# Row maxima turned on GpSimd's DMA queue, SyncE's transfers in another order, layer norm operations one to a slot

## The chip, the cores and the metric

One Trainium2 chip. The program runs on all 8 cores; the time is that of the slowest core, in microseconds (us) on the device, and the number to predict is the median over runs. Engines: TensorE (PE, its weight loads PEld), VectorE (DVE), ScalarE (ACT), GpSimd (POOL) and SyncE (SP), which here only issues DMAs.

## The reference, cut to what matters

```python
x = x + attn_a(layernorm(x))        # T 1024, E 128, 16 heads of 8; biases, relative position table
x = x + ffn(layernorm(x))           # ffn(t): layernorm(t + outs) * ln_g + ln_b, outs a routed attention
x = x + attn_b(layernorm(x))        # 16 heads, causal
x = x + ffn(layernorm(x))
# attn_a: softmax(q k^T / sqrt(8) + rel_emb[:, i - j]) v
# attn_b: softmax(q k^T / sqrt(8), causal) v, then out_proj
# layernorm: (x - mean) / sqrt(var + 1e-5)
```

Of `ffn` the kernel computes the layer norm with `ln_g` and `ln_b`, without `outs`. It computes attention A over one batch row's 1024 tokens on each core (all 16 heads), layer norms chunk by chunk, and attention B for the core's own quarter of the query rows. Four cores share a batch row; nothing passes between cores.

## The kernel before, in words

The 1024 tokens are 8 blocks of 128, in 4 chunks of 2 blocks (W = 256 columns). Heads come in 4 sets of 4. A **group** n is one (chunk, set of heads) pair, `place_of(n)`: groups 0 to 7 alternate chunks 0 and 1 for one set of heads after the other, groups 8 to 11 are chunk 2, 12 to 15 chunk 3. Each group has 16 **steps** (8 key blocks, 2 pairs of heads); one step is a **slot** of the program.

Attention A takes two passes. First `score` units: queries times keys, 128x512 on TensorE, of which VectorE takes row maxima (`use_score`, L1073; where the relative position table matters it adds `hankel` in the same operation, L1080). `combine` (L1091) reduces them to `mx`, 8 maxima for each query; POOL splits `mx` into three bf16 parts (`split_maxima`, L1262 to L1270); TensorE turns them into rows (unit `maxima`, L634), ScalarE copies them to `mx_rows` (`move_maxima`, L851). `turn_maxima` on SyncE stores these 6 KB to DRAM (`m_rows`, L470), waits for the landing, and loads them as three further rows of `q2` (L475, two DMAs). With them in place the second pass, `step` (L649), gives scores less their maximum straight away, keys on the partitions; `hankel_p` (L658) adds the position table for the first chunks' near blocks, ScalarE takes exp (L870), `weigh` (L676) multiplies by v, `empty` (L877) and `turn` (L686, L1103, L1276) bring the result back. A group's first step waits for `mx_loaded`, and the first far step of a set of heads for `hankel_p_loaded`.

The order is written out once, in `program()`: a tuple of items that every engine walks, each doing its own part. `extra` holds what is put between the steps, by slot: scores of groups n + 1 and n + 2 (one a slot), `combine` at slot 5 of the group before, `maxima` at slot 9, `turn` at slot 4. When a chunk's attention A is complete (`DONE`), its layer norms and attention B follow in slots given by `AT_STEP` and `B_FROM`: `ln_x`, `ln_keys`, `ln_done` on VectorE with the power -1/2 (`make_rstd`, L1245) and `add_shift` (L1286) on POOL, then `yT` and `kqv` on TensorE, `split` into three bf16 parts on POOL (L1295 to L1301), `kstore` and `kload` by SyncE, and `attend_b`. SyncE walks the same tuple: at every `maxima` it turns them and then issues the loads that later groups need (`load_k`, `load_q`, `load_bias` of `hankel`, `load_bias_parts` of `hankel_p`).

An engine carries out its own instructions in order, so an item whose wait is not yet satisfied holds all that stands behind it on that engine; SyncE's waits hold its later DMAs in the same way.

Of the kernel before, what the change touches and what calls it, by code (L numbers as in the profile page):

```python
# [112 lines left out]
def program():  # L113
# [32 lines left out]
    out += score_units(0) + [("combine", 0)] + ahead[:3] + [("maxima", 0), ("v",)] + ahead[3:]  # L146
# [15 lines left out]
    out += [(what, c) for what in ("ln_x", "ln_keys", "ln_done", "yT", "kqv", "split")]  # L162
# [68 lines left out]
def layers(nc, x_in, wq, bq, wk, bk, wv, bv, rel, in_projT, out_projT, ln_g, ln_b, own_in, mask_in, out):  # L231
    with ExitStack() as ctx:
# [171 lines left out]
        def _(sp):  # L404
# [62 lines left out]
            def turn_maxima(n):  # L467

                wait_taken(sp, ("maxima", n))
                sp.dma_start(m_rows[n].rearrange("a r p b t -> (a r p b) t"), mx_rows[n % 2][:, :])\  # L470
                  .then_inc(mx_stored, 16)
                sp.wait_ge(mx_stored, 16 * (n + 1))
                c, g = place_of(n)
                for r in range(2):
                    sp.dma_start(q2[64 * r + ROWS:64 * r + FULL_ROWS, 2 * g:2 * g + 2, W * c:W * (c + 1)],  # L475
                                 m_rows[n, :, r].rearrange("a p b t -> a p (b t)")).then_inc(mx_loaded, 16)

# [501 lines left out]
        def _(dve):  # L979
# [450 lines left out]
```

## Time and profile before

| | |
|---|---|
| median of 3 runs | 368.72 us (367.6 to 369.25) |
| the profiled execution | 365.95 us; its spans 356.7 to 363.2 us |
| core shown in the rows | core 2, span 363.2 us |
| TensorE busy | 310.1 us, 85% of the span |
| VectorE, ScalarE, GpSimd busy | 244.5, 213.0, 72.6 us |
| granted TensorE clock, mean of core 2 | 0.950 |

TensorE is the engine with most busy time, but its share is a mean: the span has a start (0 to 45 us) with projections and the first scores, 16 groups (45 to 316 us) and a tail (316 to 363 us) with the last chunk's layer norms and attention B. A busy time is read within one of these, and next to it which wait ended last. A profile's DMA issue row shows only the issue; when the data has landed is seen from the instruction that waits for it, or in the chain of waits as a piece called DMA.

### The profile page before, as it was taken

How to read it: one execution, taken by the hardware profiler on the slowest of the kernel's cores; microseconds unless marked ns; L12 is line 12 of the kernel's file. 1: busy time of each engine (PE TensorE's matmuls, PEld its weight loads, DVE VectorE, ACT ScalarE, POOL GpSimd, SP SyncE). 2: the span in 40 equal slices, each digit the busy share in tenths (PEclk: the TensorE clock that was granted, in tenths of full speed). 3: DMA queues.
4: the chain of work that ended last, by engine and by line, in shares of the span. 5: the costliest groups of instructions: out<-in, count | busy, mean ns of one | idle time of the engine just before them, and what ended most of it. 6: DMA issues, size and time to landing. Idle time of an engine off the chain costs nothing.

```text
span 363.1 us, 8308 instructions; the slowest of 8 cores (356.7 to 363.2 us)
## 1 busy us (share of the span) xinstructions
PE 310.1 (85%) x3221; PEld 133.3 (37%) x3221; DVE 244.5 (67%) x600; ACT 213.0 (59%) x427; POOL 72.6 (20%) x167
## 2 busy tenths in 40 slices
PE   5787679798989999999977997898898798897883
PEld 1431422232233333332434443333542344345661
DVE  6679573587688777869785788889669331422872
ACT  3450043466477576666765996687657889404860
POOL 6612035041810110103332210103041000110000
PEclk9995666989999999999989999999999999999997
DMA  6577498407434200000030300000012000000000
GB/s 125 105 244 153 130 214 182 137 3 141 104 119 137 84 0 27 2 22 3 2 88 2 82 11 7 1 3 3 2 38 55 5 3 2 5 0 2 2 2 4
DMA packets 21836, 20.44 MB, mean 56 GB/s; under 512 B 2402, under 2 KB 18482, under 8 KB 21798
## 3 DMA queue, kind: packets, MB, share of 16 engines
q1 hardware_dynamic: 21798, 19.93, 22.6%
q8 instruction: 25, 0.41, 0.5%
q14 instruction: 13, 0.11, 0.1%
HBM read 15.75 MB, written 4.17 MB: 55 GB/s over the span
## 4 chain that ended last, share of the span: by engine, by line
PE 40%; DVE 20%; issue 16%; DMA 12%; ACT 7%; POOL 4%; SPq 0%; POOLq 0%; ACTq 0%; DVEq 0%
DVE row_max L1073 11%; PE work L676 10%; DMA m_rows<-mx_rows 7%; PE work L649 6%; PE work L658 6%; PE work L627 4%; ACT probs L870 3%; DMA hankel_p<-rel_p_rows 3%; DVE work L1080 3%; DVE minus_bmax L1155 2%; PE work L792 2%; PE work L755 2%; DMA q<-m_rows 2%; PE work L767 1%; PE work L745 1%
## 5 line engine op out<-in xcount | busy, mean ns | idle before, releaser
L870 ACT ACTIVATE probs<-work 128x512 f32<-128x512 f32 x256 | 143.1, 601 | 70.8 <-PE work L658 35.5
L1073 DVE TENSOR_REDUCE row_max<-work 128x1 f32<-128x512 f32 (+1 forms) x240 | 143.3, 630 | 44.6 <-PE work L627 43.7
L627 PE MATMUL work<-k,q 48*128 48x512 bf16 x256 | 92.6, 408 | 4.2 <-DVE row_max L1073 2.3
L649 PE MATMUL work<-q,k 51*128 51x256 bf16 x512 | 86.3, 280 | 5.0 <-DMA q<-m_rows 4.9
L676 PE MATMUL work<-probs,v_aug 128*9 128x256 f32 x1024 | 82.3, 392 | 3.4 <-ACT outT L877 2.8
L649 PEld LDWEIGHTS work<-q,k 51*128 51x128 bf16 x512 | 27.1, 96 | 77.7 <-issue 37.6
L1155 DVE TENSOR_REDUCE minus_bmax<-work 128x1 f32<-128x256 f32 (+3 forms) x32 | 25.9, 816 | 19.9 <-PE work L746 15.6
L658 PE MATMUL work<-hankel_p,ident_b 128*128 128x512 bf16 (+1 forms) x144 | 35.9, 360 | 2.2 <-DMA hankel_p<-rel_p_rows 2.2
L1276 POOL TENSOR_TENSOR x<-x,att 128x64 f32<-128x64 f32 x16 | 5.1, 320 | 141.8 <-DVE att L1103 128.6
L1080 DVE CUSTOM_DVE_ANT_1 work<-work,hankel 128x512 f32<-128x512 f32 (+2 forms) x48 | 26.6, 560 | 9.0 <-PE work L627 9.0
L627 PEld LDWEIGHTS work<-k,q 48*128 48x128 bf16 x256 | 24.0, 95 | 16.4 <-DVE row_max L1073 7.0
L676 PEld LDWEIGHTS work<-probs,v_aug 128*9 128x9 f32 x1024 | 16.3, 88 | 32.8 <-ACT probs L870 17.1
L1245 POOL TENSOR_TENSOR rstd<-var_eps,minus_half 128x2 f32<-128x2 f32 (+2 forms) x14 | 10.3, 739 | 70.8 <-DVE var_eps L1004 60.8
L792 PE MATMUL work<-k2b 128*128 128x512 bf16 x71 | 18.8, 426 | 4.1 <-POOL k2b L1316 4.1
L940 ACT ACTIVATE xT<-work,minus_bmax 128x256 f32<-128x256 f32 (+3 forms) x16 | 12.7, 796 | 12.7 <-DVE minus_bmax L1155 12.7
L745 PE MATMUL work<-k2b,q2b 128*128 128x512 bf16 (+1 forms) x48 | 14.1, 349 | 5.8 <-ACT xT L940 2.4
L940 ACT ACTIVATE xT_keys<-work,minus_bmax 128x256 f32<-128x256 f32 (+3 forms) x16 | 12.8, 799 | 6.9 <-DVE minus_bmax L1155 6.6
L658 PEld LDWEIGHTS work<-hankel_p,ident_b 128*128 128x128 bf16 x144 | 10.4, 100 | 17.4 <-issue 11.1
L755 PE MATMUL work<-ident,xT_keys 128*128 128x128 f32 x80 | 11.9, 279 | 2.0 <-ACT xT L940 1.2
L755 PE MATMUL work<-ident,xT 128*128 128x128 f32 x80 | 11.9, 280 | 1.2 <-ACT xT L940 0.8
L792 PEld LDWEIGHTS work<-k2b 128*128 128x128 bf16 x71 | 7.5, 107 | 14.1 <-POOL k2b L1316 4.1
L851 ACT ACTIVATE mx_rows<-work 24x128 bf16<-24x128 f32 x16 | 4.1, 257 | 11.4 <-PE work L634 11.3
(142 smaller groups left out, 325.1 us busy)
## 6 DMA issues: line engine op xcount, KB each, us to landing
hankel_p<-rel_p_rows SPq DMA_DIRECT2D x4, 1536.0 KB, 13.0
hankel<-rel_f_rows SPq DMA_DIRECT2D x4, 1024.0 KB, 7.0
q<-q_rows SPq DMA_DIRECT2D x14, 96.0 KB, 2.2
k<-k_rows SPq DMA_DIRECT2D x6, 204.0 KB
k_rows<-parts SPq DMA_DIRECT2D x6, 192.0 KB
kb_rows<-kq_parts SPq DMA_DIRECT2D x18, 64.0 KB, 2.1
k2b<-kb_rows SPq DMA_DIRECT2D x6, 192.0 KB, 3.7
q_rows<-parts SPq DMA_DIRECT2D x6, 128.0 KB, 7.7
```

Of the source, the lines that this page charges most:

```text
L627: end(nc.tensor.matmul(ps[:, :], q2[rows, 2 * g + h // 2, q0:q0 + P], k2[rows, 2 * g + h // 2, HALF * kh:HALF * (kh + 1)], start=True, sto ...
L649: last = nc.tensor.matmul(dst[:, p], k2[rows, 2 * g + p, P * jb:P * (jb + 1)], q2[rows, 2 * g + p, W * c:W * (c + 1)], start=(p == 0), sto ...
L658: last = nc.tensor.matmul(dst[:, :, 0:P * blocks], ident_b[:, :], hankel_p[g % 2][:, r:GH:2, part, P * first:P * (first + blocks)], start= ...
L676: last = nc.tensor.matmul(acc[32 * h:32 * h + VW, 0:W], v_aug[:, jb, GH * g + h, :], probs[at % BUFS][:, r, W * p:W * (p + 1)], start=(jb ...
L745: nc.tensor.matmul(ps[:, k0:k1], q2b[c % 2][:, p, :], k2b[:, p, k0:k1], start=True, stop=True)
L755: last = nc.tensor.transpose(ps[:, P * jb:P * (jb + 1)], probs_b[p % 2][:, P * jb:P * (jb + 1)], ident[:, :])
L792: nc.tensor.matmul(ring[i % RING][:, :], zeros[:, 0:P], zeros[:, 0:HALF], start=True, stop=True)
L870: nc.scalar.activation(probs[at % BUFS][:, r, :], ring[s % RING][:, :], ACT.Exp).then_inc(exp_made, 1)
L940: nc.scalar.activation(probs_b[p % 2][:, 0:keys], ps_of(unit)[:, 0:keys], ACT.Exp, bias=minus_bmax[:, c % 2, p:p + 1]).then_inc(unit_moved, 1)
L1073: last = nc.vector.tensor_reduce(maxima[:, kh:kh + 1], ps[:, 0:near], AX.X, ALU.max)
L1080: last = nc.vector.tensor_tensor_reduce(out=far, in0=far, in1=bias, scale=1.0, scalar=LOWEST, op0=ALU.add, op1=ALU.max, accum_out=maxima[: ...
L1155: nc.vector.tensor_reduce(minus_bmax[:, c % 2, p:p + 1], ps_of(unit)[:, 0:W * (c + 1)], AX.X, ALU.max, negate=True).then_inc(bmax_made, 1)
```

## The change

1. `turn_maxima` leaves SyncE. `store_maxima` at the item `maxima` and `load_maxima` at a new item `mload`, two slots later, issue the same three DMAs from POOL. `later_constants` on POOL moves from behind `combine` to behind `mload`.
2. SyncE's other transfers in another order. `rel_p_rows` is stored ahead of the q0 rows and the first `hankel_p` loaded right behind them; the q1 rows are stored behind maxima 0; `load_k` and `load_q` for the third and fourth set of heads come two groups later, `load_bias_parts(1)` at step (1, 0, 1).
3. `ln_x`, `ln_keys` and `ln_done` become five items with parts, `LN_PARTS`: one 128x128 operation per slot, from slot 5 to 16 (before: three bursts at slots 7, 9 and 13). `yT` and all that follows stand two slots later, `B_FROM` too.

```diff
-AT_STEP = {"ln_x": 7, "ln_keys": 9, "ln_done": 13, "yT": 17, "kqv": 19, "split": 19, "kstore": 23, "qrows": 27,
-           "kload": 29}
-B_FROM, B_APART = (35, 51, 36), (1.1, 1.7, 1.02)
+AT_STEP = {"ln_x": 5, "ln_gain": 7, "ln_keys": 10, "ln_stats": 12, "ln_done": 15, "yT": 19, "kqv": 21, "split": 21,
+           "kstore": 25, "qrows": 29, "kload": 31}
+B_FROM, B_APART = (37, 53, 38), (1.1, 1.7, 1.02)
+LN_PARTS = {"ln_x": (0, 1), "ln_gain": (None, 0, 1), "ln_keys": (0, 1), "ln_stats": (0, 1, None),
+            "ln_done": (0, 1)}
...
             at(s0 + max(len(later) + 3, 6), ("maxima", n + 1))
+            at(s0 + max(len(later) + 5, 8), ("mload", n + 1))
...
-            at(s0 + slot | 1, (what, c))
+            if what in LN_PARTS:
+                for i, part in enumerate(LN_PARTS[what]):
+                    at(s0 + slot + i, (what, c, part))
+            else:
+                at(s0 + slot | 1, (what, c))
...
             store_rows("k", ("k0", "k1"), 1, slice(0, T))
-            store_rows("q0", ("q0",), 1, PIECES["q0"])
             sp.wait_ge(rel_split, 2)
             sp.dma_start(rel_p_rows, rel_p[:, :, :]).then_inc(rel_p_stored, 16)
+            store_rows("q0", ("q0",), 1, PIECES["q0"])
+            sp.wait_ge(rel_p_stored, 16)
+            load_bias_parts(0)
             sp.wait_ge(ones_stored, 16)
             load_k(1)
             load_q(1, "q0", rows_loaded[1])
             load_bias(1)
-            store_rows("q1", ("q1",), 0, PIECES["q1"])
             for what, *args in PROGRAM:
                 if what == "maxima":
                     n = args[0]
-                    turn_maxima(n)
+                    wait_taken(sp, ("maxima", n))
                     if n == 0:
-                        sp.wait_ge(rel_p_stored, 16)
-                        load_bias_parts(0)
-                    if n in (0, 2):
-                        load_k(n // 2 + 2)
-                        load_q(n // 2 + 2, "q0", rows_loaded[n // 2 + 2])
+                        store_rows("q1", ("q1",), 0, PIECES["q1"])
+                    elif n in (2, 4):
+                        load_k(n // 2 + 1)
+                        load_q(n // 2 + 1, "q0", rows_loaded[n // 2 + 1])
                     elif n in (1, 3):
                         load_bias(n // 2 + 2)
-                    elif n < 2 * GROUPS:
+                    if GROUPS <= n < 2 * GROUPS:
                         load_q(n - GROUPS, "q1", later_loaded[n - GROUPS])
-                    if n == 0:
-                        load_bias_parts(1)
-                elif what == "step" and args in ([2, 0, 1], [4, 0, 1]):
+                elif what == "step" and args in ([1, 0, 1], [2, 0, 1], [4, 0, 1]):
                     load_bias_parts(args[0] // 2 + 1)
...
+            def ln_keys(c, i):
+
+                if i == 0:
+                    dve.wait_ge(rstd_made, chunk_norm[0])
+                    dve.wait_ge(shifted, c + 1)
+                    wait_own()
+                ins = nc.vector.scalar_tensor_tensor(block(c, i), w[:, i], rstd[:, i:i + 1], xs[:, i], ALU.mult, ALU.add)
...
+            def store_maxima(n):
+
+                wait_taken(pool, ("maxima", n))
+                pool.dma_start(m_rows[n].rearrange("a r p b t -> (a r p b) t"), mx_rows[n % 2][:, :])\
+                    .then_inc(mx_stored, 16)
+
+            def load_maxima(n):
+
+                pool.wait_ge(mx_stored, 16 * (n + 1))
+                c, g = place_of(n)
+                for r in range(2):
+                    pool.dma_start(q2[64 * r + ROWS:64 * r + FULL_ROWS, 2 * g:2 * g + 2, W * c:W * (c + 1)],
+                                   m_rows[n, :, r].rearrange("a p b t -> a p (b t)")).then_inc(mx_loaded, 16)
...
+                elif what == "maxima":
+                    store_maxima(*args)
+                elif what == "mload":
+                    load_maxima(*args)
                     later_constants(*args)
```

Where this moves instructions, at three places.

SyncE's queue from the q0 rows to the fourth `hankel`-sized load, before (`parts` are the bf16 parts of k and q, `mx_rows` the maxima):

```order
L432 DMA q_rows<-parts 12x8x512 x6
L508 DMA rel_p_rows<-rel_p 16x1920
L438 DMA k<-k_rows 51x2x1024 x2
L446 DMA q<-q_rows 48x2x512 x2
L454 DMA hankel<-rel_f_rows 128x4x512
L432 DMA q_rows<-parts 16x8x512 x6
L470 DMA m_rows<-mx_rows 24x128
L475 DMA q<-m_rows 3x2x256 x2
L463 DMA hankel_p<-rel_p_rows 128x12x512
L438 DMA k<-k_rows 51x2x1024 x2
L446 DMA q<-q_rows 48x2x512 x2
L463 DMA hankel_p<-rel_p_rows 128x12x512
```

and in the change:

```order
L505 DMA rel_p_rows<-rel_p 16x1920
L441 DMA q_rows<-parts 12x8x512 x6
L472 DMA hankel_p<-rel_p_rows 128x12x512
L447 DMA k<-k_rows 51x2x1024 x2
L455 DMA q<-q_rows 48x2x512 x2
L463 DMA hankel<-rel_f_rows 128x4x512
L441 DMA q_rows<-parts 16x8x512 x6
L463 DMA hankel<-rel_f_rows 128x4x512
L472 DMA hankel_p<-rel_p_rows 128x12x512
L447 DMA k<-k_rows 51x2x1024 x2
L455 DMA q<-q_rows 48x2x512 x2
```

The first `hankel_p` went from the ninth row to ahead of the first k, the maxima's rows are gone, and the second k stands behind the second `hankel_p`.

POOL in group 8, between the sums of groups 7 and 8 (`kq_parts` is chunk 0's `split`, `xs` chunk 1's shifted x), before:

```order
L1295 CAST kq_parts<-kq_f 128x320
L1297 TENSOR_TENSOR kq_rest<-kq_f,kq_parts 128x320
L1299 CAST kq_parts<-kq_rest 128x320
L1301 TENSOR_TENSOR kq_parts<-kq_rest,kq_parts 128x320
L1276 TENSOR_TENSOR x<-x,att 128x2x32
L1262 TENSOR_SCALAR mx_parts<-mx 128x8
L1264 TENSOR_TENSOR mx_rest<-mx,mx_parts 128x8
L1266 TENSOR_SCALAR mx_parts<-mx_rest 128x8
L1268 TENSOR_TENSOR mx_rest<-mx_rest,mx_parts 128x8
L1270 TENSOR_SCALAR mx_parts<-mx_rest 128x8
L1245 TENSOR_TENSOR rstd<-var_eps,minus_half 128x2
L1286 TENSOR_TENSOR xs<-x,shift 128x256
```

and in the change:

```order
L1310 TENSOR_SCALAR mx_parts<-mx_rest 128x8
L1349 CAST kq_parts<-kq_f 128x320
L1351 TENSOR_TENSOR kq_rest<-kq_f,kq_parts 128x320
L1353 CAST kq_parts<-kq_rest 128x320
L1355 TENSOR_TENSOR kq_parts<-kq_rest,kq_parts 128x320
L1285 TENSOR_TENSOR rstd<-var_eps,minus_half 128x2
L1340 TENSOR_TENSOR xs<-x,shift 128x256
L1315 DMA m_rows<-mx_rows 24x128
L1323 DMA q<-m_rows 3x2x256 x2
L1285 TENSOR_TENSOR rstd<-var_eps,minus_half 128x2
```

The parts of the keys moved from ahead of the maxima's parts to between them and the maxima's store.

VectorE in the same group, chunk 1's layer norms, before:

```order
L1073 TENSOR_REDUCE row_max<-work 128x1 x2
L994 BN_STATS stats<-x 128x6 x2
L998 BN_AGGR mean_var<-stats 128x2 x2
L1004 TENSOR_SCALAR var_eps<-mean_var 128x2
L1116 SCALAR_TENSOR_TENSOR w<-x,mean_var,gain 128x128 x2
L1073 TENSOR_REDUCE row_max<-work 128x1 x2
L1127 SCALAR_TENSOR_TENSOR x<-w,rstd,xs 128x128 x2
L994 BN_STATS stats<-x 128x6 x2
L998 BN_AGGR mean_var<-stats 128x2 x2
L1007 TENSOR_SCALAR var_eps<-mean_var 128x2
L1073 TENSOR_REDUCE row_max<-work 128x1 x4
```

and in the change:

```order
L1111 BN_STATS stats<-x 128x6
L1069 TENSOR_REDUCE row_max<-work 128x1
L1111 BN_STATS stats<-x 128x6
L1069 TENSOR_REDUCE row_max<-work 128x1
L1119 BN_AGGR mean_var<-stats 128x2 x2
L1125 TENSOR_SCALAR var_eps<-mean_var 128x2
L1069 TENSOR_REDUCE row_max<-work 128x1
L1141 SCALAR_TENSOR_TENSOR w<-x,mean_var,gain 128x128
L1069 TENSOR_REDUCE row_max<-work 128x1
L1141 SCALAR_TENSOR_TENSOR w<-x,mean_var,gain 128x128
L1069 TENSOR_REDUCE row_max<-work 128x1
```

A row maximum now stands between any two of the layer norm's operations.

## Rows read from the trace of the kernel before

**Rows 1.** Windows by group: length, busy PE, PEld, DVE, ACT, POOL; clock, DMA, GB/s

```profile
45.33:69.86 24.53, 19.85 (x129) 5.61 (x130) 11.72 (x30) 9.16 (x17) 8.09 (x9) 0.75 0.71 163
69.86:85.87 16.01, 15.28 (x128) 4.66 (x129) 11.69 (x35) 9.32 (x18) 4.26 (x18) 0.79 0.18 56
85.87:101.72 15.85, 15.59 (x140) 5.07 (x141) 11.46 (x31) 9.39 (x18) 8.80 (x9) 1.00 0.63 142
101.72:115.32 13.60, 12.39 (x131) 4.29 (x128) 11.38 (x35) 9.45 (x19) 1.42 (x6) 1.00 0.31 91
...
174.32:189.74 15.42, 13.52 (x161) 6.43 (x159) 12.78 (x34) 11.41 (x26) 5.95 (x13) 1.00 0.12 31
...
224.17:240.48 16.31, 14.51 (x173) 5.83 (x169) 14.89 (x29) 12.60 (x26) 2.03 (x7) 1.00 0.02 5
```

**Rows 2.** Chain that ended last, 30 to 86 us: start us, length us, what

```profile
36.60 6.46 DMA m_rows<-mx_rows
...
43.69 10.09 DMA hankel_p<-rel_p_rows
...
56.49 10.61 DMA m_rows<-mx_rows
...
79.35 3.31 DMA m_rows<-mx_rows
```

**Rows 3.** Timeline of SyncE's issues: start us, us of issuing, line, transfer

```profile
26.22 0.51 SPq L508 DMA_DIRECT2D rel_p_rows<-rel_p  x1
...
109.06 0.30 SPq L470 DMA_DIRECT2D m_rows<-mx_rows  x1
110.33 0.55 SPq L475 DMA_DIRECT2D q<-m_rows  x2
...
186.18 0.55 SPq L470 DMA_DIRECT2D m_rows<-mx_rows  x1
...
271.98 1.30 SPq L470 DMA_DIRECT2D m_rows<-mx_rows  x1
274.32 0.56 SPq L475 DMA_DIRECT2D q<-m_rows  x2
```

**Rows 4.** Timeline of TensorE at group starts and table matmuls; in brackets idle before, releaser

```profile
45.33 0.39 PE L649 MATMUL work<-q,k 51*128 51x256 bf16 x1 [1.70 <-DMA q<-m_rows]
...
51.61 0.27 PE L649 MATMUL work<-q,k 51*128 51x256 bf16 x1
53.83 0.56 PE L658 MATMUL work<-hankel_p,ident_b 128*128 128x256 bf16 x3 [1.95 <-DMA hankel_p<-rel_p_rows]
...
69.86 0.28 PE L649 MATMUL work<-q,k 51*128 51x256 bf16 x1 [2.73 <-DMA q<-m_rows]
...
91.36 0.50 PE L658 MATMUL work<-hankel_p,ident_b 128*128 128x256 bf16 x3
...
276.07 0.28 PE L649 MATMUL work<-q,k 51*128 51x256 bf16 x1 [0.18 <-DMA q<-m_rows]
```

**Rows 5.** Busy times in the window behind group 1's first wait

```profile
71.00:78.00 7.00, 6.96 (x52) 1.94 (x49) 5.33 (x18) 3.94 (x8) 2.24 (x10) 0.51 0.21 78
```

**Rows 6.** Timeline of POOL in group 8

```profile
179.62 0.45 POOL L1295 CAST kq_parts<-kq_f 128x320 bf16<-128x320 f32 x1 [8.07 <-ACT vB L898]
...
182.58 0.24 POOL L1262 TENSOR_SCALAR mx_parts<-mx 128x8 bf16<-128x8 f32 x1
...
183.99 0.73 POOL L1245 TENSOR_TENSOR rstd<-var_eps,minus_half 128x2 f32<-128x2 f32 x1
184.69 0.73 POOL L1286 TENSOR_TENSOR xs<-x,shift 128x256 f32<-128x256 f32 x1
```

**Rows 7.** Timelines of VectorE and ScalarE: the last maximum of group 9, the copy of group 11

```profile
181.35 0.17 DVE L1091 TENSOR_REDUCE mx<-row_max 128x8 f32<-128x16 f32 x1
...
218.60 0.25 ACT L851 ACTIVATE mx_rows<-work 24x128 bf16<-24x128 f32 x1
```

**Rows 8.** The page's DMA issues: count, KB each, median us to landing

```profile
hankel_p<-rel_p_rows SPq DMA_DIRECT2D x4, 1536.0 KB, 13.0
hankel<-rel_f_rows SPq DMA_DIRECT2D x4, 1024.0 KB, 7.0
```

More of the change, by code:

```diff
@@ L145, in program @@
     ahead = score_units(1)[:EARLY]
-    out += score_units(0) + [("combine", 0)] + ahead[:3] + [("maxima", 0), ("v",)] + ahead[3:]
+    out += score_units(0) + [("combine", 0)] + ahead[:3] + [("maxima", 0), ("mload", 0), ("v",)] + ahead[3:]
     behind = []
@@ L161, in program @@
     out += [("turn", NG - 1)] + rest + [("warm", 42)]
-    out += [(what, c) for what in ("ln_x", "ln_keys", "ln_done", "yT", "kqv", "split")]
+    out += [(what, c, part) for what in ("ln_x", "ln_gain", "ln_keys", "ln_stats", "ln_done") for part in LN_PARTS[what]]
+    out += [(what, c) for what in ("yT", "kqv", "split")]
     out += [("warm", 10), ("qrows", c), ("krows", c, 0)]
@@ L465, in load_bias_parts @@
                                      [[1, P], [RPAD, 3 * GH], [1, FAR * P]])).then_inc(hankel_p_loaded[g % 2], 16)
[L467 to L476, printed above, removed]
             def store_kb(c):
@@ L1120, in ln_keys, with block, statistics, spread @@
-            def ln_keys(c):
-                dve.wait_ge(rstd_made, chunk_norm[0])
-                dve.wait_ge(shifted, c + 1)
+            def block(c, i):
+                return x[:, CB * c + i]
+            def statistics(c, i):
+                ins = nc.vector.bn_stats(stats[:, i, :], block(c, i))
+                if i == CB - 1:
+                    then_own(ins)
+            def spread(twice):
                 wait_own()
-                for i, t in enumerate(blocks(c)):
-                    last = nc.vector.scalar_tensor_tensor(x[:, t], w[:, i], rstd[:, i:i + 1], xs[:, i], ALU.mult, ALU.add)
+                for i in range(CB):
+                    last = nc.vector.bn_aggr(mean_var[:, i, :], stats[:, i, :])
@@ L1128, in ln_keys @@
                 then_own(last)
                 wait_own()
-                chunk_norm[0] = variances([x[:, t] for t in blocks(c)], P)
-            def ln_done(c):
-                normalise(chunk_norm[0], [(x[:, t], y[:, t]) for t in blocks(c)], P).then_inc(keys_normed, 1)
+                norms[0] += 1
+                chunk_norm[0] = norms[0]
+                if twice:
+                    nc.vector.tensor_scalar(var_eps[:, 0:CB], mean_var[:, 0:CB, 1], 1.0 + EPS, EPS * EPS, ALU.mult,
+                                            ALU.add).then_inc(var_made, 1)
+                else:
+                    nc.vector.tensor_scalar(var_eps[:, 0:CB], mean_var[:, 0:CB, 1], EPS, None, ALU.add)\
+                      .then_inc(var_made, 1)
@@ new lines, in ln_x, with ln_gain @@
+            def ln_x(c, i):
+                if i == 0:
+                    dve.wait_ge(attended, DONE[c])
+                statistics(c, i)
+            def ln_gain(c, i):
+                if i == 0:
+                    dve.wait_ge(b_loaded, 16 * 6)
+                ins = nc.vector.scalar_tensor_tensor(w[:, i], block(c, i), mean_var[:, i, 0:1], gain[:, :],
+                                                     ALU.subtract, ALU.mult)
+                if i == CB - 1:
+                    then_own(ins)
@@ L1135, in cut_kq, with ln_done @@
+            def ln_done(c, i):
+                if i == 0:
+                    dve.wait_ge(rstd_made, chunk_norm[0])
+                ins = nc.vector.tensor_scalar(y[:, CB * c + i], block(c, i), mean_var[:, i, 0:1], rstd[:, i:i + 1],
+                                              ALU.subtract, ALU.mult)
+                if i == CB - 1:
+                    ins.then_inc(keys_normed, 1)
             def cut_kq(c):
@@ L1224, in _ @@
                         cut_kq(item[1])
-                elif what in ("combine", "ln_x", "ln_keys", "ln_done", "ln_out", "ln_out_done"):
-                    {"combine": combine, "ln_x": ln_x, "ln_keys": ln_keys, "ln_done": ln_done,
-                     "ln_out": ln_out, "ln_out_done": ln_out_done}[what](item[1])
+                elif what in ("ln_gain", "ln_stats") and item[2] is None:
+                    spread(what == "ln_gain")
+                elif what in LN_PARTS:
+                    {"ln_x": ln_x, "ln_gain": ln_gain, "ln_keys": ln_keys, "ln_stats": ln_stats,
+                     "ln_done": ln_done}[what](item[1], item[2])
+                elif what in ("combine", "ln_out", "ln_out_done"):
+                    {"combine": combine, "ln_out": ln_out, "ln_out_done": ln_out_done}[what](item[1])
         @block.gpsimd
@@ L1381, in _ @@
                     remain(*args)
-                elif what == "ln_x":
+                elif what == "ln_gain" and args[1] is None:
                     make_rstd(P, CB)
-                    add_shift(*args)
-                elif what == "ln_keys":
+                    add_shift(args[0])
+                elif what == "ln_stats" and args[1] is None:
                     make_rstd(P, CB)
```

15 lines of the change are left out of this document (7 added, 8 removed).

## The prediction

> **What bounds the kernel now.** I read the windows by head group first. A group is the 16 `step` items of one (chunk, four heads) pair; I count groups 0 to 15, and a slot is one step. From group 3 on TensorE hardly waits: 12.39 us busy of 13.60 in group 3, 15.59 of 15.85 in group 2, at a granted clock of 1.00 [rows 1]. The first two groups are different: group 0 holds 24.53 us for the same work as group 2, group 1 holds 16.01 us for the same work as group 3, at mean clocks of 0.75 and 0.79. So the excess lies between 45 and 86 us.
>
> Then the chain of waits for that stretch, which tells what it is [rows 2]: transfers of a few KB. The row maxima of a group go through DRAM (`m_rows`) to be turned. The store takes 6.46, 10.61 and 3.31 us for groups 0, 1 and 2, and the load of a 1536 KB table (`hankel_p`) is in the chain for 10.09 us. Nothing in a 6 KB store asks for 10 us: SyncE's queue for group 4, with nothing ahead of it, has the store issued at 109.06 and the load that waits for it at 110.33 [rows 3], 1.27 us. The long ones stand behind big tables in SyncE's one queue. TensorE's own rows give the price at the end that matters [rows 4]: it idles 1.70 us ahead of group 0, 1.95 ahead of the first `hankel_p` matmul, 2.73 ahead of group 1. Each stall is also followed by a lower clock: 71 to 78 us runs at 0.51, the 1.2 GHz level, with TensorE busy 6.96 of 7.00 us [rows 5].
>
> **Part 1, SyncE's order and the queue: what goes.** The table of group 0 (`load_bias_parts(0)`) is now issued ahead of the next heads' k and q, right behind the q0 rows, so at about 27 us (the place where `rel_p_rows` stood, 26.22 [rows 3]) instead of 43.69, and is needed at about 50. Its 10.09 us [rows 2] leave 13 us of room, so the 1.95 us wait goes. What is late next: k, q and `hankel` of heads 4 to 7, pushed back by those 10 us; scores first read them in slot 6 of group 0, about 49 us. Their issues follow within some 4 us, and 1536 KB ahead of them cost the 10 us of the row: they land by about 45, so I cost that at nothing; the cover is 4 us. The q1 stores, six DMAs, move behind maxima 0 and no longer stand ahead of it.
>
> The maxima's store and loads go out on POOL's queue. TensorE reaches step 0 at 45.33 - 1.70 = 43.63 us; the copy to `mx_rows` ends at 36.60, when its store is issued [rows 2], so 7.0 us are there. The gain is 1.70 us.
> Group 0 then: the first eight steps as before, 45.33 to the last step ahead of the table at 51.61 + 0.27 = 51.88, 6.55 us (still at the low level for most of it). The second half without stall, as group 2 runs it: 91.36 to 101.72, 10.36 us [rows 4, 1]. Group 1 as group 3, 13.60; group 2 stays 15.85. Sum 46.36 against the 24.53 + 16.01 + 15.85 = 56.39 of before: 10.03 us less. **Part 1 gives 1.70 + 10.03 = 11.7 us**, about half of it waits and half the clock that follows them.
>
> **Part 2, what POOL's queue costs.** No DMA is issued by POOL in the trace. Call P the time from the end of the copy to the landing. On SyncE's empty queue it is 1.27 for the store plus 1.75 for the two loads (issued 274.32, step begins 276.07 [rows 3, 4]), 3.0 us. Lower bound: P = 3.0. Upper bound: the worst rows of a loaded queue, 6.46 for the store alone and more, or about 8. POOL is an engine whose smallest job of arithmetic, two numbers a partition, takes 0.73 us [rows 6]; I take 0.7 us for each of three issues that follow one another, **P = 5.1**. That is nearer the low end, because the loads are small and the queue is POOL's alone.
> How long a group can wait is read from the copy to its first step. Group 4: 109.06 to 115.32, 6.3 us, and groups 2, 6 and 8 are like it. Group 11: 218.85 to 224.17, 5.3 us, and 12 is like it [rows 1, 3, 7]. The others have more room, as they end on the longer steps or carry more work. At 5.1 none of these stalls.
> Two groups do. At the place shown, POOL now makes the three parts of chunk 0's keys (`split`) ahead of maxima 9's store. VectorE's maximum ends at 181.52 [rows 7]; POOL's five small operations take 1.4, the parts 2.7 (179.62 to the x addition before 182.58), `rstd` and `xs` 1.43 more [rows 6]: store at 187.1, landed at 192.2, and group 9 wants to begin at 189.74: 2.5 us. In SyncE's order it went out at 186.18, held by six key stores [rows 3], so one wait takes the other's place. Group 14 is alike: SyncE's store stood at 271.98; POOL is free about then, 271.98 + 5.1 = 277.1 against 276.07: 1.0 us. Group 10 is of this kind with room left. **Part 2 costs 3.5 us**; bounds 0.5 (P = 3.0) to 21 (P = 8, worked below).
>
> **Part 3, the layer norm in single items.** No VectorE work is added: the same two statistics, aggregates and two pairs of 128x128 operations for each chunk, with a score's row maximum between them, as the order shows. Group 8, which has chunk 1's, has TensorE idle 15.42 - 13.52 = 1.90 us [rows 1]; groups 7 and 12 are of this kind. The burst only delays rows that VectorE owes anyway, and chunk steps start two slots earlier and end two later. The new aggregate stands one slot ahead of the operation that needs POOL's `rstd`, 0.73 us, covered by one row maximum. Bounds: a gain of 3 (half of the idle time of all three), a loss of 1 (that wait, three times). I take a **gain of 1.0**. Attention B starts two slots later everywhere and still ends inside group 15; the last chunk's tail has the same instructions, so 0.
>
> **Part 4, the clock after the new stall.** Group 9's 2.5 us is close to the 2.73 us ahead of group 1, after which group 1 took 16.01 - 13.60 = 2.4 us too long [rows 1, 4, 5]. Half of that, as these groups also wait for ScalarE and VectorE: **cost 1.2**; bounds 0 and 4.8.
>
> **Sum:** -11.7 + 3.5 - 1.0 + 1.2 = -8.0 us. The profiled execution took 365.95 us (span 363.2 in the rows of its slowest core), so 358.0 by that one. It lies 2.8 below the median of the three runs, 368.72; the same 8.0 from the median is **360.7 us**.
>
> Here the Trainium skill has a rule against the change. The rows show POOL's small operation at 0.24 us while VectorE is busy [rows 6]; that says nothing yet of its DMAs. The page "SBUF — State Buffer", in its part on who interferes with whom, says that a DMA issued from GpSimd has its descriptors written by GpSimd's own cores, which are locked out while VectorE runs an operation in a two-port mode, and gives about 3.1 us against 0.62 for one such transfer. By that rule the third rival below would hold. VectorE's operations are here nearly all reductions out of PSUM, so I give it a small chance.
> The other way, the page "DMA: Bandwidth & Descriptors" (latency table) has about 1 us to the first byte from GpSimd and 0.6 from SyncE; an estimate from it would put P near 4 and the sum some 1.5 us lower than mine.
>
> **The rivals.**
> *The small transfers don't get past the big ones.* Both queues end in the same DMA engines. SyncE issues `hankel` and `hankel_p` (1024 and 1536 KB [rows 8]) on the same semaphore as maxima 1's store. For it: the store of before took 10.61 us in such company. Against it: that one stood in the same queue. Store 10.6 and load 2.4 from about 53 us would begin group 1 at 66 instead of 60.5: 5.5 us and 2.0 of clock back. -8.0 + 7.5 = -0.5, 368.2 us. By the arbitration section of the same DMA page, an engine goes round its queues packet by packet, which speaks against this.
> *P near 6.* Groups 11 and 12 then stall 0.7 each, group 9 3.4, group 14 1.9, with clock 2.4 and 0.5 for part 3: -11.7 + 6.7 + 2.4 - 0.5 = -3.1, 365.6 us.
> *Slower: P near 8.* POOL needs about 1.7 us for each issue because its core shares a path with VectorE or because each DMA is made by software. Then groups 2, 4, 6, 8 stall 1.7 each (6.8), 11 and 12 2.7 each (5.4), 9 5.4, 14 3.9: 21.5. -11.7 + 21.5 - 1.0 + 1.2 = +10.0, 378.7 us. It decides from P = 6.7, where the stalls are 11.
> *Better.* P = 3.5 leaves one stall of 0.9, no clock is lost, and part 3 gives 2.5: -13.3, 355.4 us.
> *The change does not do what it says:* excluded in the main, as the order shows all 48 maxima DMAs on POOL and none on SyncE.
>
> **How the numbers follow.** Forecast 0.45, better 0.12, P near 6 0.19, not past the big ones 0.09, slower 0.15. Under 0.5% (1.8 us) a measurement of this kernel can't tell from no change. Faster by more: 0.45 + 0.12 + most of 0.19 = 0.74; within: 0.10; slower: 0.16. The range goes from 353.5, the better case with 2 us for part 3 at its good end and the chip's own spread, to 370, past P near 6 and the case of the big transfers. It leaves out the slow case, 0.15, and little else.
>
> **What would show it.** Right: no wait for `hankel_p` and no wait for `q<-m_rows` ahead of groups 1 and 2; clock 1.0 from about 50 us; group 3 begins near 90 us (before 101.72); short waits ahead of groups 9 and 14 alone. Part 2 is mis-sized if waits for `q<-m_rows` stand ahead of 11, 12 or the even groups: P is then over 5.3 or 6.3. Part 1 is wrong if group 1 still begins after a wait of several us, or if VectorE or TensorE waits for `k`, `q` or `hankel` in group 0. Part 3 is wrong if VectorE waits for `rstd` at `ln_done`. The prediction as a whole fails if waits of over 11 us in total come with the POOL queue.

## The result and the profile after

The changed kernel takes 397.03 us (median of 4 runs, 396.08 to 398.48) beside 368.99 us for the one before on the same chip: a ratio of 1.077, 95% interval 1.073 to 1.082. Forecast were 360.7 us and a range to 370. It is 28 us slower.

The profiled execution took 396.9 us, its slowest core 394.1. The windows of that core by head group answer to [rows 1]; the columns are the same, and a group's window ends with the wait ahead of the next one.

```profile
49.17:72.19 23.02, 16.76 (x129) 5.27 (x130) 11.22 (x29) 9.17 (x17) 7.68 (x10) 0.87 0.52 116
72.19:96.31 24.12, 16.08 (x129) 4.81 (x129) 11.78 (x35) 9.54 (x18) 8.16 (x24) 0.71 0.36 90
96.31:118.86 22.55, 19.51 (x139) 5.64 (x139) 11.98 (x31) 9.77 (x18) 4.62 (x10) 0.80 0.25 51
118.86:141.65 22.79, 15.16 (x127) 4.65 (x128) 11.81 (x35) 9.55 (x18) 9.07 (x12) 0.80 0.35 97
141.65:159.25 17.60, 17.60 (x140) 5.41 (x141) 11.70 (x31) 9.62 (x18) 3.13 (x9) 0.88 0.08 24
```

Groups 0 to 3 hold 92.48 us, against 24.53 + 16.01 + 15.85 + 13.60 = 69.99 before: 22.5 of the 30.9 us by which the two spans differ. TensorE's busy time in them went from 63.11 to 67.51 us, so 4.4 us are a lower clock (0.71 to 0.87), and the other 18.1 are idle. Group 0 begins 3.8 us later (45.33 to 49.17), and everything from group 4 on takes 4.6 us more. Group 5 (159.25 to 172.85) is already as group 3 was before: 13.60 us at 1.00.

The chain of waits of the same stretch (start us, length us, what) names the idle time:

```profile
36.63 6.97 DMA m_rows<-mx_rows
...
44.49 4.64 DMA q<-m_rows
...
57.56 8.35 DMA m_rows<-mx_rows
...
66.76 5.39 DMA q<-m_rows
...
82.75 6.46 DMA m_rows<-mx_rows
...
107.45 8.52 DMA m_rows<-mx_rows
...
128.46 6.58 DMA m_rows<-mx_rows
```

It is the trip of the row maxima again, store and load, and in each of the first five groups. The wait table has it as the one large entry of TensorE (us in total, times, longest):

```profile
PE work L645 <- DMA q<-m_rows: 34.3, 8, 8.0
```

Now SyncE's timeline beside it (start us, us of issuing, transfers):

```profile
57.30 0.38 SPq L463 DMA_DIRECT2D hankel<-rel_f_rows  x1
57.72 0.51 SPq L472 DMA_DIRECT2D hankel_p<-rel_p_rows  x1
82.49 0.74 SPq L447 DMA_DIRECT2D k<-k_rows  x2
...
107.18 0.38 SPq L463 DMA_DIRECT2D hankel<-rel_f_rows  x1
128.19 0.74 SPq L447 DMA_DIRECT2D k<-k_rows  x2
```

POOL's stores of maxima 1 to 4 go out at 57.56, 82.75, 107.45 and 128.46, each within 0.3 us of something big from SyncE. Both wait for the same copy. The store of maxima 0, at 36.63, has another company: `hankel` of heads 4 to 7, which the new order issues at 33.28, and the q1 stores, from 36.35 on. Before, SyncE could not do that: in one queue its program issued the tables only when the loads of the maxima had been issued (maxima 1: 67.12 then 67.72). Two questions to the DMA view, the first on the stretch 107 to 108 us, the second on 279 to 283, where SyncE moves nothing (KB each, median us from issue to landing):

```profile
hankel<-rel_f_rows SPq DMA_DIRECT2D x1, 1024.0 KB, 8.6
m_rows<-mx_rows POOLq DMA_DIRECT2D x1, 6.0 KB, 8.5
...
q<-m_rows POOLq DMA_DIRECT2D x2, 3.0 KB, 1.8
m_rows<-mx_rows POOLq DMA_DIRECT2D x1, 6.0 KB, 1.8
```

A 6 KB store lands with the table that was issued 0.27 us ahead of it, 8.5 and 8.6 us; alone it takes 1.8.

The same view counts packets, the pieces that the DMA engines move, by queue (q1 is SyncE's; q0 is POOL's, as it is the only one that moves anything while a store of POOL is alone). Three stretches: 107.45 to 114.25, from the issue of maxima 3's store; 114.25 to 116, which ends as it lands; and 82.75 to 85, behind the issue of maxima 2's store, beside k and q (packets, MB, share of 16 engines):

```profile
q1 hardware_dynamic: 428, 0.88, 65.9%
...
q0 software_dynamic: 32, 0.01, 1.8%
...
q0 software_dynamic: 26, 0.00, 1.3%
```

A store has 32 packets. Beside the table none of them moves for 6.8 us, in which 428 of the table's 528 do, and all 32 go in the last stretch. In the quiet store at 279.86 they go between 281.0 and 281.3. So it is the data that stands behind the table, and not only the signal that it has landed: the landing follows the last packet by about half a microsecond in both cases. Beside k and q, 26 of the 32 go in the first 2.3 us, and the last six between 87.5 and 89.

The page of this kernel has nothing left of the waits for `hankel_p`: that part did what was forecast.

### The profile page after: what moved, and what is told of

Read it like the earlier page. It is cut to its first block, busy times and chain, and to the rows that moved or that the text cites. A ratio compares the mean times of both kernels' runs of the same rounds, so it can differ in the third digit from the quotient of the medians.

```text
span 394.0 us, 8323 instructions; the slowest of 8 cores (387.6 to 394.1 us)
## 1 busy us (share of the span) xinstructions
PE 316.9 (80%) x3221; PEld 135.2 (34%) x3221; DVE 246.5 (63%) x600; ACT 214.0 (54%) x427; POOL 100.7 (26%) x215
## 4 chain that ended last, share of the span: by engine, by line
PE 37%; DVE 18%; DMA 17%; issue 15%; POOL 6%; ACT 5%; POOLq 0%; ACTq 0%; DVEq 0%
DVE row_max L1069 10%; DMA m_rows<-mx_rows 10%; PE work L672 10%; DMA q<-m_rows 7%; PE work L645 7%; PE work L623 4%; PE work L654 4%; DVE minus_bmax L1191 2%; ACT probs L866 2%; PE work L751 2%; PE work L788 2%; DVE work L1076 2%; POOL k2b L1413 1%; POOL q L1323 1%; PE work L763 1%
## 5 line engine op out<-in xcount | busy, mean ns | idle before, releaser
L1069 DVE TENSOR_REDUCE row_max<-work 128x1 f32<-128x512 f32 (+1 forms) x240 | 145.5, 631 | 76.1 <-PE work L623 75.3
L645 PE MATMUL work<-q,k 51*128 51x256 bf16 x512 | 89.9, 291 | 32.7 <-DMA q<-m_rows 30.0
L623 PE MATMUL work<-k,q 48*128 48x512 bf16 x256 | 95.8, 424 | 4.3 <-DVE row_max L1069 1.4
L672 PE MATMUL work<-probs,v_aug 128*9 128x256 f32 x1024 | 85.4, 405 | 1.9 <-ACT outT L873 1.3
L654 PE MATMUL work<-hankel_p,ident_b 128*128 128x512 bf16 (+1 forms) x144 | 34.8, 352 | 0.0
L1323 POOL DMA_DIRECT2D q<-m_rows x32 | 18.0, 565 | 54.1 <-DMA m_rows<-mx_rows 53.8
L623 PEld LDWEIGHTS work<-k,q 48*128 48x128 bf16 x256 | 24.5, 97 | 18.1 <-DVE row_max L1069 5.2
L1315 POOL DMA_DIRECT2D m_rows<-mx_rows x16 | 10.1, 632 | 22.2 <-ACT mx_rows L847 18.6
L654 PEld LDWEIGHTS work<-hankel_p,ident_b 128*128 128x128 bf16 x144 | 10.3, 98 | 14.6 <-issue 10.6
```

Source lines behind the costliest of these rows:

```text
L623: end(nc.tensor.matmul(ps[:, :], q2[rows, 2 * g + h // 2, q0:q0 + P], k2[rows, 2 * g + h // 2, HALF * kh:HALF * (kh + 1)], start=True, sto ...
L645: last = nc.tensor.matmul(dst[:, p], k2[rows, 2 * g + p, P * jb:P * (jb + 1)], q2[rows, 2 * g + p, W * c:W * (c + 1)], start=(p == 0), sto ...
L654: last = nc.tensor.matmul(dst[:, :, 0:P * blocks], ident_b[:, :], hankel_p[g % 2][:, r:GH:2, part, P * first:P * (first + blocks)], start= ...
L672: last = nc.tensor.matmul(acc[32 * h:32 * h + VW, 0:W], v_aug[:, jb, GH * g + h, :], probs[at % BUFS][:, r, W * p:W * (p + 1)], start=(jb ...
L1069: last = nc.vector.tensor_reduce(maxima[:, kh:kh + 1], ps[:, 0:near], AX.X, ALU.max)
L1323: pool.dma_start(q2[64 * r + ROWS:64 * r + FULL_ROWS, 2 * g:2 * g + 2, W * c:W * (c + 1)], m_rows[n, :, r].rearrange("a p b t -> a p (b t) ...
```

## The experiments

Three theories. **Company**: maxima and big transfers are now in two queues, most of them start on the same event, and they meet in the DMA engines, where the small one waits. **Own slowness**: a DMA of POOL is slow in itself. **Order**: SyncE's new order brings something too late. All ratios are to the kernel before, with 95% intervals.

**Each part of the change by itself.** Three kernels are the one before with a single part of the change.

*The queue alone*: `turn_maxima` leaves SyncE, and POOL gets `store_maxima` and `load_maxima` as in the change.

> Before, with the maxima's store and loads on POOL's queue and nothing else of the change. Collision theory: SyncE's tables, k and q now start with POOL's store instead of behind its landing, so groups 1 to 4 wait again: 385 to 400 us. Own-slowness theory: the same time, but with the landing late in every group, 7 and 10 to 13 too. Order theory: no loss of this kind, 365 to 373 us. My blind terms for this part alone: +3.5 and 1.2 for the clock, about 373 us.

388.86 us, ratio 1.053 (1.047 to 1.059). TensorE's wait table:

```profile
PE work L639 <- DMA q<-m_rows: 23.2, 6, 8.3
```

Four of the six waits stand ahead of groups 0 to 3 (8.33, 2.63, 7.63 and 2.17 us), the other two ahead of groups 9 and 14, and none ahead of groups 7 and 10 to 13, where own slowness wanted them too.

*The order alone*: the new order of SyncE's transfers, the maxima still on its queue.

> Before, with SyncE's transfers in the new order, the maxima still on SyncE's queue. Collision and own-slowness theories: the new order is sound, the tables start behind the landing of the maxima, about 360 to 366 us (my blind Part 1 was -11.7 with the queue's own 1.70 in it). Order theory: k and q of heads 8 to 15 come an item pair later and the tables late, 380 us or more.

384.57 us, ratio 1.043 (1.039 to 1.047). I had not expected this one. Wait table, and the windows of groups 2 and 4:

```profile
PE work L625 <- DMA q<-q_rows: 11.5, 2, 5.8
PE work L647 <- DMA q<-m_rows: 8.0, 2, 7.5
```

```profile
82.63:108.41 25.78, 19.77 (x140) 5.53 (x141) 11.64 (x31) 9.39 (x18) 8.79 (x9) 0.74 0.51 127
...
122.01:148.52 26.51, 20.49 (x143) 5.53 (x140) 11.64 (x31) 9.54 (x19) 1.41 (x6) 0.74 0.40 99
```

Group 2 begins at 82.63, 3.2 us ahead of before. Then groups 2 and 4 take 10 us each too much, of which 5.8 and 5.7 are waits of a score's matmul for q and k, and the rest is the clock (0.74) after them. SyncE's timeline in this kernel:

```profile
35.13 0.43 SPq L454 DMA_DIRECT2D hankel<-rel_f_rows  x1
36.64 3.00 SPq L470 DMA_DIRECT2D m_rows<-mx_rows  x1
49.44 0.61 SPq L475 DMA_DIRECT2D q<-m_rows  x2
...
79.97 0.82 SPq L438 DMA_DIRECT2D k<-k_rows  x2
```

The k of heads 8 to 11 is issued at 79.97; the trace of before has it at 44.11. The change moves it from behind maxima 0 to behind maxima 2, and the first scores that read it stand in group 2. The first three rows show a second thing: maxima 0's store is issued 1.5 us behind `hankel` of heads 4 to 7, and its loads go out 12.8 us later.

*The layer norm alone*: the single items and their slots.

> Before, with the layer norm in single items and its later slots alone. Blind forecast: -1.0 us (bounds -3 and +1), so 366 to 370 us. If the 135.1 us that groups 7 to 15 take after, in spite of 3.7 us of waits that before did not have, are this part's work, it is 365 us.

369.23 us, ratio 1.003 (1.000 to 1.006): between nothing and 2.4 us slower. The trace has one wait that the kernel before has not, 2.4 us of TensorE for attention B's keys (`k2b<-kb_rows`); no run tells whether that is this part's cost.

**Company or own slowness.**

*SyncE's loads behind the landing*, in the kernel after:

```diff
-                    wait_taken(sp, ("maxima", n))
+                    sp.wait_ge(mx_loaded, 32 * (n + 1))
```

> After, but SyncE issues what it hangs on a `maxima` item only once the turned maxima have landed (mx_loaded), and not on the same event as POOL's store. Collision theory (POOL's store and loads wait in each DMA engine for its share of SyncE's 512 to 1536 KB issued with them): the waits for q<-m_rows ahead of groups 1 to 4 shrink from 3 to 8 us to under 1 each, 360 to 372 us. Own-slowness theory (a DMA of POOL is slow in itself while VectorE works): the waits stay at 3 to 8 us, 390 us or more. Order theory (k, q and tables come too late in SyncE's new order): they come later still, so 395 us or more, with waits at step and weigh for k, q and the tables.

405.77 us, ratio 1.096 (1.090 to 1.103). The time missed what the company theory said by 34 us. The wait table shows why:

```profile
PE work L623 <- DMA q<-q_rows: 14.4, 2, 8.1
PE work L645 <- DMA q<-m_rows: 13.1, 5, 6.0
PE work L741 <- DMA k2b<-kb_rows: 10.0, 2, 5.4
```

The waits for the maxima fell from 34.3 to 13.1 us, as that theory wants. But k and q, late already, came later still, and attention B's keys, which SyncE stores, were held by the new wait too. One repair uncovered the other fault and made a third. So the same edit was put where neither can happen, into the queue alone (before's order):

> As the queue alone, in before's order, but SyncE issues its loads only once the turned maxima have landed, as the one queue made it do. Collision theory (maxima and tables that start together share the DMA engines, and the small one waits): the waits ahead of groups 2 and 3 shrink from 7.6 and 2.2 us to under 2 together, group 5 begins before 137 us (146.8 for the queue alone, 131.2 before), 370 to 378 us. Own-slowness theory (POOL's DMA is slow in itself): no change, 386 us or more.

374.48 us, ratio 1.016 (1.011 to 1.020), 14.4 us less than the queue alone. Its wait table:

```profile
PE work L648 <- DMA hankel_p<-rel_p_rows: 4.2, 1, 4.2
PE work L639 <- DMA q<-m_rows: 3.5, 3, 1.7
```

Company it is, for 14 of the queue's 20 us. The 5.8 us left are what POOL's queue costs together with this experiment's own wait: the longer trip, and `hankel_p`, which now goes out behind the landing of the maxima (44.48 us) and not behind the issue of their loads (43.69 before), and is waited for 4.2 us instead of 1.9.

*The tables in four pieces*, in the kernel after (the same for `hankel_p`):

```diff
-                sp.dma_start(hankel[g % 2][:, :, :, :], ...)
+                for h in range(GH):
+                    sp.dma_start(hankel[g % 2][:, h, :, :], ...)
```

> After, with each table loaded in four transfers, one per head, 256 and 384 KB instead of 1024 and 1536. If a DMA engine finishes its share of one transfer before it turns to the other queue, maxima 1's store (issued 57.56, landed 65.91) now waits behind a quarter: landed by 61 or so, the waits ahead of groups 1, 3 shrink from 6.3 and 3.1 us to 1 or 2, 385 to 392 us (groups 2 and 4, beside k and q, and the late k and q remain). If it takes its queues in turn by packets and is only shared, or works off SyncE's queue whole, nothing changes: 395 to 399 us.

390.04 us, ratio 1.060 (1.053 to 1.067). The DMA view of 102.4 to 102.9 us, where the first piece goes out with maxima 3's store:

```profile
hankel<-rel_f_rows SPq DMA_DIRECT2D x1, 256.0 KB, 3.1
m_rows<-mx_rows POOLq DMA_DIRECT2D x1, 6.0 KB, 3.0
```

The store again lands with what was issued just ahead of it, now after 3.0 us and not 8.5, although three more pieces follow; the wait ahead of group 3 is gone. With maxima 1, whose store meets eight pieces, it took 7.1 us for 8.35, and the wait only went from 6.26 to 5.14. So the pieces gave 7 us, most of it where only one table is in flight.

*No tables after the first ones*, in the kernel after: SyncE's loads of `hankel` from heads 8 on and of `hankel_p` from heads 4 on are left out, the first tables serve all heads, and so the biases are others.

> After, without SyncE's loads of hankel for heads 8 to 15 and of hankel_p for heads 4 to 15 (the first tables are used for all heads, so the biases are not the reference's); k and q are loaded as in after. Collision theory: the waits for q<-m_rows ahead of groups 1 and 3, beside the tables, go from 6.3 and 3.1 us to under 0.5, those ahead of groups 2 and 4, beside k and q, stay at some us; 380 to 388 us. Own-slowness theory: all four waits stay, 394 us or more.

378.16 us, ratio 1.027 (1.022 to 1.032). Groups 1 and 3 wait for nothing, groups 2 and 4 still 3.4 and 4.2 us. The DMA view of 95 to 96 us, maxima 3's store, and of 74 to 76 us, maxima 2's:

```profile
m_rows<-mx_rows POOLq DMA_DIRECT2D x1, 6.0 KB, 1.7
...
k<-k_rows SPq DMA_DIRECT2D x2, 204.0 KB
q<-q_rows SPq DMA_DIRECT2D x2, 96.0 KB
m_rows<-mx_rows POOLq DMA_DIRECT2D x1, 6.0 KB, 5.7
```

So the store of maxima 3 takes 8.5 us beside a table of 1024 KB, 3.0 beside a piece of 256, and 1.7 alone. Own slowness is out.

**The order, mended.** The order alone, with k and q of heads 8 to 15 where before has them:

```diff
-                    elif n in (2, 4):
-                        load_k(n // 2 + 1)
-                        load_q(n // 2 + 1, "q0", rows_loaded[n // 2 + 1])
+                    if n in (0, 2):
+                        load_k(n // 2 + 2)
+                        load_q(n // 2 + 2, "q0", rows_loaded[n // 2 + 2])
```

> As the order alone (maxima on SyncE's queue), but k and q of heads 8 to 15 are loaded again behind maxima 0 and 2, where before has them, and not behind maxima 2 and 4. Order alone stood 3.2 us ahead of before at group 2's start (82.63 against 85.87) and lost 9.9 and 10.6 us in groups 2 and 4, with 11.5 us of waits for q<-q_rows. Theory A (the loss of the new order is the k and q that come too late): those waits go, 362 to 368 us. Theory B (the loss is the tables' new places, which crowd the queue whatever k and q do): 378 us or more.

365.43 us, ratio 0.992 (0.989 to 0.994). The windows of its groups 0 to 2:

```profile
50.76:66.74 15.98, 15.98 (x129) 5.18 (x130) 11.21 (x29) 9.01 (x17) 8.07 (x9) 0.89 0.36 101
66.74:82.68 15.94, 12.47 (x131) 4.30 (x128) 11.38 (x35) 9.61 (x19) 4.23 (x18) 1.00 0.64 157
82.68:98.52 15.84, 15.57 (x139) 5.07 (x140) 11.46 (x31) 9.40 (x18) 8.79 (x9) 1.00 0.61 147
```

The late k and q cost 19 us; without them the new order is worth 3.

**Both repairs in the whole change.** The kernel after, with k and q moved back and SyncE's loads behind the landing:

> After (POOL's queue, the new order, the layer norm in single items) with its two suspected costs taken away together: k and q of heads 8 to 15 behind maxima 0 and 2 as before has them, and SyncE's loads behind the landing of the maxima. If the late k and q and the company in the DMA engines are all of the loss, the 28 us go but for what POOL's slower queue costs by itself (6 us in the repaired queue alone), and the new order's 3 us come back: 366 to 374 us. If something else of the change costs (the layer norm's slots beside POOL's issues, say), 380 us or more.

383.31 us, ratio 1.039 (1.034 to 1.044): outside what I expected. The first half was mended (group 5 began at 132.47 and not at 159.25), but the window of group 9 reads

```profile
191.91:215.64 23.73, 18.89 (x192) 9.60 (x193) 13.46 (x28) 14.03 (x34) 6.39 (x14) 0.86 0.16 38
```

against 18.15 us after, and group 14 takes 24.44 against 18.72. The repair's own wait did that (TensorE waits 3.56 and 3.40 us in them for `k2b`, attention B's keys, which SyncE stores and loads), so it was limited to the groups that load tables, k and q:

```diff
-                    sp.wait_ge(mx_loaded, 32 * (n + 1))
+                    if n < 2 * GROUPS:
+                        sp.wait_ge(mx_loaded, 32 * (n + 1))
+                    else:
+                        wait_taken(sp, ("maxima", n))
```

> As e9_both_repaired, but SyncE waits for the landing of the maxima only for the first eight groups, in which it loads tables, k and q; from maxima 8 on it waits for the copy alone, as after. In e9_both_repaired groups 9 and 14 took 23.7 and 24.4 us against 18.2 and 18.7 after: SyncE's wait held attention B's key stores too (issued 191.92 and 284.86), and TensorE waited 7.0 us for k2b. Theory (late k and q and the company in the DMA engines are the whole loss, the rest of e9 was this wait of the experiment): 383.3 less 11, 370 to 375 us. If the layer norm's slots or POOL's issues cost in the later groups: 379 us or more.

374.36 us, ratio 1.016 (1.010 to 1.020). The two repairs take back 22.5 of the 28 us. What is left is as many microseconds as in the queue alone with SyncE's loads behind the landing (374.48), but they are not the same ones. There TensorE waited 3.5 us for the maxima; here it is 14.4 us, most of it in two places:

```profile
49.00 0.39 PE L648 MATMUL work<-q,k 51*128 51x256 bf16 x1 [5.71 <-DMA q<-m_rows]
...
83.99 0.28 PE L648 MATMUL work<-q,k 51*128 51x256 bf16 x1 [4.05 <-DMA q<-m_rows]
```

The store of maxima 0 (36.53) still meets `hankel` of heads 4 to 7, issued at 34.22 by the new order, and takes 7.35 us; that of maxima 2 (73.87) goes out 7 us behind two tables and takes 5.8. A wait for the landing of the last maxima does not keep the next ones from meeting what it let go. So company is not wholly repaired here, and the new order's 3 us did not come back.

**A version that beats both.** The order with k and q back, and `hankel` of heads 4 to 7 behind maxima 0:

> As e5_order_k_back, but hankel of heads 4 to 7 is loaded behind maxima 0 and not ahead of it. In e5_order_k_back maxima 0's store took 12.4 us (36.62 to 48.99) behind that table and TensorE idled 7.1 us ahead of group 0. Theory (one queue in order: the small store waits for all that is ahead of it): store landed by 40, group 0 begins at 44 instead of 50.8 with under 0.5 us of idle, 357 to 361 us. Rival (VectorE then waits for hankel in group 0, which lands about 50 when it is wanted about 50): the gain is given back there, 363 to 366 us.

Ratio 0.992 (0.986 to 0.998), no better than without that edit. The time is the rival's, the mechanism is not: VectorE's wait table has no wait for `hankel`. Nor did the theory hold: the store of maxima 0 now stood behind `hankel_p`, k and q without `hankel`, and still took 6.33 us (37.99 to 44.32), and TensorE waited 3.11 us ahead of group 0. Group 0 began at 48.13 us instead of 50.76, and group 3 at 100.26 instead of 98.52. What gave it back stands in the wait table and in the window of group 2, which took 15.84 us at 1.00 without the edit:

```profile
PE work L647 <- DMA q<-m_rows: 6.4, 3, 3.1
...
81.61:100.26 18.65, 18.39 (x140) 5.42 (x141) 11.84 (x31) 9.40 (x18) 8.79 (x9) 0.82 0.66 165
```

Group 2 has almost no idle time, but a clock of 0.82. Then the other tables spread as well, so that little is in the queue when maxima come:

```diff
+                    if n in (0, 3):
+                        load_k(2 + n // 3)
+                        load_q(2 + n // 3, "q0", rows_loaded[2 + n // 3])
+                    elif n in (2, 4, 6):
+                        load_bias_parts(n // 2)
```

> As e10_hankel1_behind, with the other tables spread so that nothing big is in the queue when maxima come: hankel_p of heads 4, 8, 12 on behind maxima 2, 4, 6, k and q of heads 12 to 15 behind maxima 3. In e5_order_k_back maxima 1, 2 and 3's stores took 4.3, 5.3 and 6.1 us and group 2 waited 2.3 us. Theory: all stores 1.3 to 3 us, no wait for q<-m_rows over 0.5 us from group 0 on, 354 to 359 us. Rival (hankel_p now lands after it is wanted, in the second half of groups 2, 4 and 6): waits for hankel_p of some us each, 360 us or more.

361.55 us, ratio 0.982 (0.977 to 0.986): the fastest of all, 7 us below before, though 2.6 above what I expected. Its chain shows what the spreading reached and what not:

```profile
35.63 8.95 DMA m_rows<-mx_rows
...
55.03 7.76 DMA m_rows<-mx_rows
...
73.43 3.12 DMA m_rows<-mx_rows
```

From maxima 2 on the stores are short (3.1 us, and 2.7 for the one at 103.37). The first two still stand behind a table, k and q in one queue, and TensorE waits 3.6 and 1.8 us ahead of groups 0 and 1.

## Why the prediction was wrong

**Part 1, inside the groups: near, once the rest is mended.** It put groups 0, 1 and 2 at 16.90, 13.60 and 15.85 us, 10.0 less than before. The order with k and q back has 15.98, 15.94 (2.28 of it a wait) and 15.84: 8.6 less. In the change as it stands they took 23.02, 24.12 and 22.55.

**Part 1, the 1.70 us ahead of group 0: wrong in sign.** I wrote that k, q and `hankel` of heads 4 to 7 land by about 45, and that only the first scores of group 0 needed them. After, `hankel` is issued at 33.28 us and takes 14.8, to 48.1. More is wrong than 3 us of lateness: the maxima's store, at 36.6, was the first thing it would hold. Group 0 begins at 49.17 after, at 51.17 with the order alone and at 50.76 with the order and k and q back, for the forecast 43.63. In the mended order this term is -5.4 us and not +1.7, and 8.6 - 5.4 = 3.2 is the 3.1 us measured.

**Part 1, what is late next: the step that failed first.** I followed one step that was pushed back, k and q of heads 4 to 7, and not the other that the diff moves outright, k and q of heads 8 to 15, by two groups. Alone it costs 19 us (384.57 to 365.43). Nothing was needed for it but the place where the scores of group 4 begin.

**Part 2, P in quiet: near; that the queue is POOL's alone: the step that failed for the queue.** I took 5.1 us from copy to landing; with nothing else under way it is 4.7 to 4.9. The way there was partly luck: the 0.7 us for an issue came from POOL's `rstd`, an operation of another kind, while other small operations in the same rows take 0.24; an issue takes 0.64 and 0.56. The rows are POOL's timeline at maxima 13, which TensorE then did not wait for, and TensorE's at groups 9 and 14:

```profile
279.86 0.64 POOL L1315 DMA_DIRECT2D m_rows<-mx_rows  x1 [0.72 <-ACT outT_b L952]
281.95 1.12 POOL L1323 DMA_DIRECT2D q<-m_rows  x2 [1.45 <-DMA m_rows<-mx_rows]
```

```profile
218.88 0.28 PE L645 MATMUL work<-q,k 51*128 51x256 bf16 x1 [1.10 <-DMA q<-m_rows]
...
305.42 0.28 PE L645 MATMUL work<-q,k 51*128 51x256 bf16 x1 [2.45 <-DMA q<-m_rows]
```

The two stalls forecast, 2.5 and 1.0 us, are 1.10 and 2.45. That the sums agree (3.5 and 3.55) is luck. Group 9 is as I described it: POOL makes the keys' parts, `rstd` and `xs` until 214.3, and the store goes out at 214.26. Group 14's store is not late, it has company: attention B's key stores go out at 298.68, 0.13 us ahead of it, it takes 3.3 us, and P is 6.9; group 10 is like it, with P 6.4 and a stall of 0.19. Ahead of groups 0 to 4 P is between 11 and 15 us, beyond the upper bound of 8. I took 5.1 because "the queue is POOL's alone"; the DMA engines behind it are not.

**The rival that came true** was "the small transfers don't get past the big ones", with a chance of 0.09. Its price for group 1 was good: group 1 was to begin 22.4 us after group 0 and begins 23.0 after it, though a shorter store (8.35 us for 10.6) and a longer load (5.4 for 2.4) make that up. It failed in two ways. I priced it at group 1 alone, though the stores of groups 0 to 4 all have company, k and q being nearly as bad as a table; 7.5 us became 14 in the queue alone. And I argued against it with a rule. The row says 8.5 us beside 8.6. By the Trainium skill, "DMA: Bandwidth & Descriptors", section "Queues, rings and completion order", a DMA engine goes round its queues packet by packet. The trace does not agree beside the table, where 428 packets of one queue went before the first of the other's 32; beside k and q it fits better, where 26 of the 32 went early. The same section also says that the write that raises a DMA's semaphore lands only after every earlier write of that DMA engine, across its queues. Nothing in the trace speaks against that sentence, but it is not what held the store of maxima 3: its packets themselves went late, and the landing followed the last of them by about half a microsecond. Why the engines let them wait beside a table and not beside k and q, no run here tells. Nor does any run put the store on the queue of a third engine, so whether this is so of any second queue or of POOL's alone stays open.

**The rule on GpSimd's descriptors** ("SBUF — State Buffer" of the Trainium skill, who interferes with whom) would have made trips long. The trace shows no sign of it: maxima 13's store landed in 1.8 us with VectorE busy for 1.75 us of them. But VectorE was mostly reducing rows from PSUM there, so a two-port operation, which the rule is about, is not in this row.

**Part 3** was forecast at -1.0 and is between 0 and +2.4. **Part 4** priced the clock after group 9's stall at 1.2; group 9 ran at 1.00, so 0 there, and group 14 at 0.91, where it took 18.72 us against 18.43 before. Most of the clock was lost in groups 0 to 4.

**The sum by the runs**: order as changed +15.8, queue +19.6, layer norm about +1, together 36.5; measured 28. They overlap: the kernel after has no wait for `q<-q_rows` at all, as its steps are late already when k and q come.

## What to carry to other kernels

A transfer that is moved to a second queue loses its wait and also its order: list what the first queue issues on the same event, since that was serialised and will now start with it. A small transfer on the critical path wanted the DMA engines free here, not a queue of its own: leaving its queue as it was and moving the big ones to where fewer small ones follow gave 2%, while its own queue cost 1.6% even with SyncE's loads held back. And two sums that agree show nothing yet: the two repaired kernels had the same time and different waits. And of a reordered list of transfers, write down for each moved line its first reader, all of them, before pricing any.

## What the hardware showed

- A 6 KB store from POOL's queue landed 8.3 to 8.5 us after its issue beside a 1024 KB load issued 0.26 us ahead of it, 3.0 beside 256 KB, 1.7 to 1.8 alone. Its data waited, not only its signal: none of its 32 packets moved in 6.8 us, while 428 of the load's did.
- Size is not the measure: beside k and q, 2 x 204 and 2 x 96 KB, it took 5.7 to 6.6 us, with 26 of the 32 packets through in the first 2.3 and the last six late.
- POOL spends 0.64 us on issuing a store and 0.56 on a load, SyncE 0.30 and 0.28; from store to load the quiet trip is 2.09 us on POOL's queue and 1.27 on SyncE's.
